# The k and v products of tiles 26 to 48 in three fp32r products each

**Profiler page.** The page is one execution under the profiler, slowest core; times in us unless marked ns, Lnnn a source line. Parts: engine busy times, 40 slices in busy tenths (PEclk is TensorE's granted clock), DMA queues, the critical chain, the costliest instruction groups (busy, mean ns, idle before and its releaser), DMA issues. The chain is left out here.

```text
span 2399.4 us, 64993 instructions
## 1 busy us (share of the span) xinstructions
PE 2203.9 (92%) x26460; PEld 1979.6 (83%) x26460; DVE 1959.4 (82%) x3210; ACT 1060.1 (44%) x2204; POOL 468.9 (20%) x421
## 2 busy tenths in 40 slices
PE   6999989999999999999999999999999965697972
PEld 3556678999999999999989999999989965697972
DVE  8776568999999999999999999999999767543545
ACT  4754414444444444444444444444444345354441
POOL 7261010111111111111100111111100016376331
PEclk9999999999999999999999999999999965699996
DMA  6112220111111111111111111111114023354445
GB/s 166 10 30 95 105 78 5 50 50 50 50 50 50 50 50 49 44 38 33 37 48 49 50 50 50 50 50 50 50 46 117 2 67 113 97 170 158 157 155 206
DMA packets 122111, 169.31 MB, mean 71 GB/s; under 512 B 10350, under 2 KB 97924, under 8 KB 121820
## 3 DMA queue, kind: packets, MB, share of 16 engines
q1 hardware_dynamic: 106044, 129.10, 18.7%
q0 software_dynamic: 15776, 36.02, 5.1%
HBM read 62.17 MB, written 102.90 MB: 69 GB/s over the span
## 5 line engine op out<-in xcount | busy, mean ns | idle before, releaser
L1038 PE MATMUL bank<-feat,a_high 128*128 128x256 f32 x4900 | 836.8, 293 | 1.2 <-DVE a_low L869 1.0
L1038 PEld LDWEIGHTS bank<-feat,a_high 128*128 128x128 f32 x4900 | 668.9, 191 | 6.2 <-issue 1.6
L869 DVE TENSOR_TENSOR a_low<-bank,a_high 128x512 fp32r<-128x512 f32 x625 | 423.2, 677 | 99.1 <-ACT a_high L966 99.0
L1038 PE MATMUL bank<-feat,a_low 128*128 128x256 f32 x2450 | 491.4, 282 | 0.0
L966 ACT CAST a_high<-bank 128x512 fp32r<-128x512 f32 x625 | 364.9, 588 | 240.2 <-PE bank L1025 214.8
L878 DVE TENSOR_TENSOR acc<-acc,bank 128x512 f32<-128x512 f32 x625 | 418.8, 670 | 13.9 <-PE bank L1038 1.1
L1013 PE MATMUL bank<-hot_hi,hot_lo 64*64 64x98 f32 x12800 | 362.6, 250 | 21.3 <-DVE hot_hi L860 17.9
L1038 PEld LDWEIGHTS bank<-feat,a_low 128*128 128x128 f32 x2450 | 377.4, 190 | 0.0
L860 DVE TENSOR_TENSOR hot_hi<-hot_a,hot_b 128x1664 f32<-128x1664 bf16 x200 | 377.2, 1886 | 0.0
L1013 PEld LDWEIGHTS bank<-hot_hi,hot_lo 64*64 64x64 f32 x12800 | 286.0, 132 | 77.6 <-issue 29.6
L958 ACT COPY a_more<-bank 128x392 f32<-128x392 f32 x416 | 182.1, 490 | 335.8 <-PE bank L1013 335.8
(11 more groups left out here) (256 smaller groups left out, 2532.2 us busy)
## 6 DMA issues: line engine op xcount, KB each, us to landing
dispatched<-blank SPq DMA_DIRECT2D x26, 2080.0 KB, 12.6
rows<-dispatched SPq DMA_DIRECT2D x114, 130.0 KB, 2.4
feat<-feat_rows SPq DMA_DIRECT2D x25, 512.0 KB, 4.5
feat_rows<-feat_out SPq DMA_DIRECT2D x24, 512.0 KB, 2.8
later_rows<-results SPq DMA_DIRECT2D x18, 640.0 KB, 6.2
out<-acc SPq DMA_DIRECT2D x9, 640.0 KB
acc<-in_x SPq DMA_DIRECT2D x2, 2048.0 KB, 19.1
later_rows<-in_w SPq DMA_DIRECT2D x16, 256.0 KB, 4.4
```

Source lines behind the costliest of these rows:

```text
L869: nc.vector.tensor_tensor(a_low[:, slot, :, 0:w, :].rearrange("p u t (e l) -> p (t e) u l", e=2), ab[slot][:, 0:w * 2 * P].rearrange("p (h ...
L1038: last = nc.tensor.matmul(ob[slot][:, t * D:(t + 1) * D], a[:, slot, u, t, :], feat[:, s, u, h, :], start=m == 0, stop=m == len(products) - 1)
```

**Timings so far.**

| what | value |
|---|---|
| time, median of 3 | 2397.88 us (2397.08 to 2398.15) |
| profiled execution | 2401.15 us, span 2399.4 us |
| TensorE busy, whole span | 2203.9 us (92%) |
| VectorE, ScalarE, GpSimd busy | 82%, 44%, 20% |
| 240 to 270 us: PE, DVE, ACT busy | 30.00, 16.75, 14.82 us of 30 |
| granted clock, each stretch from 150 to 300 us | 1.00 |
| products of k and v, line 630, all tiles | 392 instructions, 177.5 us busy |
| front phase ends | about 306 us |

**Task.**

```python
xn = _layernorm(x, axis=-1)                          # (6250, 256)
qkv = jnp.einsum('bnd,ed->bne', xn[None], w_qkv)
q, k, v = jnp.split(qkv, 3, axis=-1)                 # 8 heads of 64 each
k = instance_norm(k)                                 # over the 64 of a head
v = instance_norm(v)
dots = jnp.einsum('bhnd,bhne->bhde', k, v)
out = jnp.einsum('bhnd,bhde->bhne', q, dots) / N
mix = jnp.einsum('bne,de->bnd', out, w_out) + b_out
x = x + gnn(xn, edge_weight, weight, bias) + mix
x = x + moe(_layernorm(x, axis=-1))
```

**Change tried.** For tiles 26 to 48, `xnT` and the weights `wkv` are each split into an fp32r high part and an fp32r low part (the difference), and the product of fp32 values is replaced by low x high, high x low and high x high, added in the same bank. ScalarE makes the high parts and VectorE the low parts: of a tile two tiles ahead, in three slots, and of the weights during tiles 21 and 22. To make room, the ring of stored features has two slots in place of four, `half_sums` lies in `feat_out`, and `pq_sb` lies in `work`.

```diff
-FS = 4
+FS = 2
+X_SLOTS = 3
+SPLIT_AT = 26
...
+    wkv_high = sb("wkv_high", [P, KD, 2 * INNER], F32R)
+    wkv_low = sb("wkv_low", [P, KD, 2 * INNER], F32R)
+    x_high = sb("x_high", [P, X_SLOTS, KD, P], F32R)
+    x_low = sb("x_low", [P, X_SLOTS, KD, P], F32R)
...
+            def tile_low(t):
+                dve.wait_ge(x_rounded, t - SPLIT_AT + 1)
+                nc.vector.tensor_tensor(x_low[:, t % X_SLOTS, :, :], xnT[:, :, t * P:(t + 1) * P],
+                                        x_high[:, t % X_SLOTS, :, :].bitcast(F32), ALU.subtract).then_inc(x_split, 1)
+
+            def weights_low(k):
+                dve.wait_ge(kv_rounded, k + 1)
+                nc.vector.tensor_tensor(wkv_low[:, k, :], wkv[:, k, :], wkv_high[:, k, :].bitcast(F32), ALU.subtract
+                                        ).then_inc(kv_split, 1)
...
                 values(t)
+                if 0 <= t - SPLIT_AT + 5 < KD:
+                    weights_low(t - SPLIT_AT + 5)
+                if SPLIT_AT <= t + 2 < TILES:
+                    tile_low(t + 2)
...
+            def tile_high(t):
+                nc.scalar.copy(x_high[:, t % X_SLOTS, :, :], xnT[:, :, t * P:(t + 1) * P]).then_inc(x_rounded, 1)
+
+            def weights_high(k):
+                act.wait_ge(s_centred, 1)
+                nc.scalar.copy(wkv_high[:, k, :], wkv[:, k, :]).then_inc(kv_rounded, 1)
...
+                if 0 <= t - SPLIT_AT + 5 < KD:
+                    weights_high(t - SPLIT_AT + 5)
+                if SPLIT_AT <= t + 2 < TILES:
+                    act.wait_ge(row_kept, (t + 2) // 2 + 1)
+                    tile_high(t + 2)
...
             def kv(t):
                 pe.wait_ge(row_kept, t // 2 + 1)
+                if t == SPLIT_AT:
+                    pe.wait_ge(kv_split, KD)
+                if t >= SPLIT_AT:
+                    pe.wait_ge(x_split, t - SPLIT_AT + 1)
...
-                    for k in range(KD):
-                        last = nc.tensor.matmul(to[t % 2][:, :], xnT[:, k, t * P:(t + 1) * P],
-                                                wkv[:, k, n * INNER:(n + 1) * INNER], start=k == 0, stop=k == KD - 1)
+                    products = [(xnT, wkv, k) for k in range(KD)]
+                    at = slice(t * P, (t + 1) * P)
+                    if t >= SPLIT_AT:
+                        pairs_of = ((x_low, wkv_high), (x_high, wkv_low), (x_high, wkv_high))
+                        products = [(a[:, t % X_SLOTS, :, :], b, k) for a, b in pairs_of for k in range(KD)]
+                        at = slice(0, P)
+                    for m, (a, b, k) in enumerate(products):
+                        last = nc.tensor.matmul(to[t % 2][:, :], a[:, k, at], b[:, k, n * INNER:(n + 1) * INNER],
+                                                start=m == 0, stop=m == len(products) - 1)
```

More of the change, by code:

```diff
@@ L197, in front @@
     ones = sb("ones", [P, P])
-    half_sums = sb("half_sums", [P, 2 * KD * HEADS, DH // 2])
     brow = sb("brow", [P, 2, D])
@@ L217, in front @@
     dots_sb = sb("dots_sb", [P, PAIRS, P])
-    pq_sb = sb("pq_sb", [P, PAIRS, D])
+    pq_sb = work[:, :, :, :].rearrange("p s t d -> p (s t) d")
     ring = sb("ring", [P, 2, KD, 2 * P])
     feat_out = sb("feat_out", [P, FS, 2, 2, D], F32R)
+    half_sums = feat_out[:, :, :, :, :].rearrange("p f t h d -> p (f t h d)").bitcast(F32)[:, 0:KD * INNER].rearrange(
+        "p (g c) -> p g c", c=DH // 2)
     kb, vb, dots, pairs, spare = bank[0:2], bank[2:4], bank[4], bank[5:7], bank[7]
@@ L235, in front @@
     s_pch = sem("a_pool_chain")
+    kv_rounded = sem("kv_weights_rounded")
+    kv_split = sem("kv_weights_split")
+    x_rounded = sem("c_tile_rounded")
+    x_split = sem("c_tile_split")
     s_ch = sem("a_vector_chain")
```

**Predicted.** TensorE was taken to bound the kernel where the change acts. From 2397.9 us, 18.5 us saved over 23 tiles and 1 us of added cost gave 2380.4 us; predicted 2380 us, range 2376 to 2386 us.

**Outcome.** Change in run time: -0.42%.

The kernel with the change takes 2387.74 us (median of 7 runs, 2383.77 to 2392.7), against 2397.88 us before (7 runs, 2394.69 to 2399.18). The ratio is 0.9958 with a 95% interval of 0.9949 to 0.9968: 10.1 us faster, where 17.9 us had been forecast.

The account below looks back on a forecast made before the run.

Parts of the forecast that it names:

- price of a product: Late tiles, TensorE: fp32r products of 512 columns take 0.21 to 0.24 us, twelve 2.6 to 2.8 us, saving 0.65 to 0.85 us a tile.
- the 1 us set aside: Copies and differences for the weights may cost 1 us together, two store slots as much in the tail; the sum adds 1.
- What bounds the loop: Late tiles: TensorE's work fills the 6.05 us turn, 3.43 us of it the eight product instructions.
- The cost of splitting: Added a tile: a rounding copy on ScalarE, estimated 0.6 us, and a difference on VectorE, estimated 0.4 us.
- the chain still fits into a turn of 5.2 us: Tile 39: new difference ready near 237.0 us, features needing it start near 238.5, so the other engines' chain fits.
- Its gain should reach the end whole: After the front phase: nothing changes there, so the front phase's gain should reach the kernel's end whole.
- The strongest counter-case: Late tiles: 512-column products at 0.43 us, twelve 5.2 us, 1.7 us more a tile, near 2437 us; chance of slower 0.02.

**Why the prediction was right in kind and missed the size.**

The measured gain of 10.1 us, against 17.9 us forecast, is TensorE's shorter products less what it then waited for others. Twelve fp32r products of 512 columns took 2.73 us where eight fp32 instructions had taken 3.43 us, so a turn of the loop fell from 6.05 to 5.36 us. Over 23 tiles that is 15.9 us. About 3.8 us of it went into three waits for VectorE that grew, and 1.4 us, in the profiled run, into a spell of the lower clock. The front phase became 10.4 us shorter. The 17.5 us forecast for it (18.5 us saved less 1 us of costs) missed that by 7.1 us: 2.6 us by the price of a product, 3.8 us by the waits, 1.4 us by the clock and 0.3 us in small terms, less the 1 us set aside.

- **What bounds the loop: right.** TensorE was said to fill the late tiles, and a shorter TensorE turn shortened the loop one for one in all plain tiles. With only the products changed, and the parts made for three tiles alone, the front phase ended at 294.47 us in place of 306.83.
- **The price of a product: in the range, set at its good end.** The prediction gave 0.21 to 0.24 us and 0.65 to 0.85 us saved a tile, and then carried 18.5 us, or 0.80 us a tile, into the sum. The first of these steps is worked out wrong: twelve at 0.24 us are 2.9 us and not 2.8, which saves 0.55 us a tile and 12.7 us in 23, so the low end of the gain was set too high. It measured 0.228 us and 0.69 us. This is a mis-sized term, worth 2.6 us. The Trainium skill, page "TensorE: Matmul & The Clock Gate", section "Wait — 56ns, not 53.3ns?", states 215.7 ns from start to start for 512 columns at the full clock; an estimate from it is 2.59 us for twelve and 0.84 us saved a tile. The trace has 228 ns for these fp32r products, and the trace decides. What makes the other 12 ns was not tried.
- **The cost of splitting: near in size, but by luck.** The rounding copy took 0.39 us and the difference 0.41 us, against estimates of 0.6 and 0.4 us. The prediction named 1 us for the parts of the weights and as much for two store slots in place of four, and its sum holds 1 us for both. With all the parts made and the products left in fp32, the loop lost 1.2 us, the front phase, which had come to this part 0.4 us earlier, ended 0.75 us later, and the kernel took 2399.41 us beside 2399.4 us before. But the loss lies elsewhere: 0.93 us in three waits for VectorE, which the prediction did not name, and 0.25 us at the weights. The two store slots cost nothing that shows: from the last dots to the edge phase it is 16.8 us before and after.
- **The step that failed: "the chain still fits into a turn of 5.2 us".** It was worked out on tile 39, a plain one, and then used for all 23. Three turns are not plain. In tiles 36 and 37 VectorE has a comparison and its sum, 3.6 us, ahead of the features' operand, and around tile 26 it has the column statistics, for which ScalarE waited 3.1 us ahead of its squares. TensorE's waits there were 0.31, 0.65 and 1.06 us before and 1.94, 1.78 and 2.07 us after. In those turns VectorE's chain sets the length, so TensorE's saving turns into idle time, and the 0.4 us difference on VectorE comes on top: from one comparison to the next VectorE takes 7.38 us before and 7.72 us after, and TensorE's turn is 7.38 and 7.74 us. The plain tile itself was read rightly: there the operand is ready 1.8 us before TensorE uses it.
- **Shown by lifting the waits.** With the comparison of the edge search in five pieces over five tiles the front phase of the changed kernel ended at 292.13 us, and with ScalarE's column roots moved behind its other work at 294.23 us. With both it ended at 290.81 us, and the same two edits in the kernel before gave 304.19 us. So the change brings 13.4 us where the waits are spread out, of which 0.3 us is the scatter of the two profiles ahead of the change. Even then it is short of 15.9 us: a first wait of 0.60 us and five turns of up to 5.73 us remain in the changed kernel, and none in the one before.
- **The low clock was not foreseen, and its cause stays open.** It came once in three profiles with a wait of 1.94 to 1.97 us at that place, so the wait alone does not bring it. The Trainium skill, page "TensorE: Matmul & The Clock Gate", in the section "What's actually happening", says that "the default state is throttled, and activity releases the throttle"; the trace agrees in that TensorE had been idle just before, but the two other profiles show such idle time without the fall. The wait of 3.5 us ahead of the edge phase gives the same picture: in seven of eight profiles the clock fell during that wait or within 1 us behind it, and in the eighth it stayed at 1.00 for 11 us more. Whether the timed runs had the fall can't be read from their times.
- **"Its gain should reach the end whole": it did, as far as the scatter lets it be read.** From the start of the edge phase to the end, eight profiles show 2087.4 to 2092.6 us. The three kernels with fp32 products have 2091.2 to 2092.6 us and the five with fp32r products 2087.4 to 2089.6 us, though nothing there was edited. Most of the difference lies behind the edge phase, where the first three have 454.7 to 457.9 us and the five 451.9 to 454.4 us. A spell of low clock of 3 to 7 us lies at the start of the edge phase in kernels of both kinds and adds to the scatter. No run here tells a cause from chance, so 3 us of the difference of any two spans is not explained.

The strongest counter-case, a product of 512 columns at 0.43 us and a kernel of 2437 us, did not come.

**What to carry to other kernels.**

When the bounding engine gets faster in a loop, check the other engines' chain not in a typical turn but in the turns that carry extra work, and count each wait that the trace already shows there. Here such a wait grew by what one or two turns save, 0.69 us each, plus the 0.3 us that the change adds on the engine waited for. Spreading 7.3 us of side work from two turns over five brought 2.25 us in the kernel before and 2.9 us in the changed one, so such pieces are worth looking at again after each speedup. A change of this size is best read from a landmark in the trace, here the start of the edge phase: the profiles differ there by some 0.7 us for reasons that lie ahead of the change, while the times of the changed kernel scattered by 9 us.

**What the runs showed of the hardware that was not expected.**

- fp32r products of 512 columns start 0.228 us apart, a little more than half of the 0.43 us of an fp32 instruction of the same size, which appears twice per product. Three fp32r products therefore cost 0.68 us against 0.86 us for one in fp32: a gain of a fifth, not a quarter.
- The granted clock fell to 0.50 for some 3 us, beginning 1.3 us after the end of a TensorE idle time of 1.94 us, and did not fall after 1.94 and 1.97 us at the same place in two other kernels, nor after 2.07 us at tile 38. In the 3.5 us of idle time ahead of the edge phase, or within 1 us behind it, it fell for 3 to 7 us in seven of eight profiles. In the eighth, with 3.53 us of idle time, it stayed at 1.00 for 11 us more.
- ScalarE's rounding copy of 128x256 from one buffer to another took 0.39 us, where its scaled copy of the same size took 0.59 us.
